# Seven products of fourteen chunks, one buffer for two sums, later transposes and a plain last store

**Profile.** One profiled execution on the slowest core, in us unless ns is written; L12 is line 12 of the kernel. 1 busy time (PEld: TensorE's weight loads), 2 busy tenths in 40 slices (PEclk: granted clock), 3 DMA queues, 4 the chain that ended last, 5 costly groups with the idle time before them and its releaser, 6 DMA issues.

```text
span 1303.3 us, 20308 instructions; the slowest of 8 cores (1295.4 to 1303.3 us)
## 1 busy us (share of the span) xinstructions
PE 1249.5 (96%) x6028; PEld 558.4 (43%) x6028; DVE 1055.5 (81%) x1459; ACT 817.2 (63%) x1298; POOL 276.7 (21%) x328
## 2 busy tenths in 40 slices
PE   3999999999999999999999999999999999999996
PEld 1444444444434344434444444444444444444442
DVE  6876787778777988988888898898988989889671
ACT  3778677874667757464664847657476574755640
POOL 3030022101212222312222131212312123121211
PEclk9999999999999999989999999999999999999999
DMA  9999399944696558657475565847568366583544
GB/s 288 327 304 309 117 292 316 295 130 151 200 243 136 115 114 142 123 100 131 93 134 107 93 122 102 154 91 123 118 109 157 82 123 118 112 142 63 90 69 60
DMA packets 258011, 198.50 MB, mean 152 GB/s; under 512 B 212336, under 2 KB 220528, under 8 KB 257648
## 3 DMA queue, kind: packets, MB, share of 16 engines
q0 software_dynamic: 36992, 118.51, 35.1%
q1 hardware_dynamic: 220912, 78.71, 30.7%
HBM read 105.96 MB, written 41.94 MB: 113 GB/s over the span
## 4 chain that ended last, share of the span: by engine, by line
PE 62%; DVE 18%; DVEq 5%; issue 5%; ACT 5%; DMA 4%; POOL 1%; SPq 0%; ACTq 0%; POOLq 0%
PE pp L1222 23%; PE pa L693 14%; PE pp L1230 11%; PE pp L1255 8%; PE pp L1237 4%; DVE u L891 3%; DVE ta L896 3%; ACT qx2o L1042 2%; DVE u L875 2%; DMA w2f<-wq 2%; DVE ks L515 1%; DVEq L517 1%; PE pp L1218 1%; PE pt L655 1%; DVE u L249 1%
## 5 line engine op out<-in xcount | busy, mean ns | idle before, releaser
L1222 PE MATMUL pp<-w1t,xf 128*128 128x512 fp8e4 x2048 | 456.0, 381 | 0.0
L693 PE MATMUL pa<-xrf,wqt 128*128 128x512 bf16 x1536 | 343.6, 384 | 5.6 <-DVE ks L515 2.9
L1222 PEld LDWEIGHTS pp<-w1t,xf 128*128 128x128 f16 x2048 | 195.8, 98 | 243.5 <-issue 18.6
L693 PEld LDWEIGHTS pa<-xrf,wqt 128*128 128x128 bf16 x1536 | 150.5, 99 | 186.1 <-issue 16.2
L1042 ACT ACTIVATE qx2o<-u,cst,st_s 128x1024 f16<-128x1024 f32 x128 | 151.3, 1228 | 75.2 <-DVEq L903 75.2
L1015 ACT ACTIVATE h<-pp,st_d 128x1024 bf16<-128x1024 f32 x128 | 140.9, 1101 | 80.8 <-PE pp L1222 79.1
L1255 PE MATMUL pp<-w2f,qx2f 128*128 128x512 fp8e4 x768 | 168.7, 382 | 7.1 <-DMA qx2f<-qx2o 4.7
L875 DVE SCALAR_TENSOR_TENSOR u<-h,ta,g 128x1024 f32<-128x1024 bf16 x128 | 160.9, 1309 | 10.0 <-ACT qx2o L1042 9.4
L1024 ACT ACTIVATE sqj<-h 128x1024 bf16<-128x1024 bf16 x128 | 135.3, 1057 | 18.9 <-ACT h L1015 0.4
L891 DVE SCALAR_TENSOR_TENSOR u<-u,ta,bl 128x4096 f32<-128x4096 f32 x32 | 143.5, 4484 | 2.8 <-issue 0.4
L896 DVE TENSOR_REDUCE ta<-u 128x1 f32<-128x4096 f32 x32 | 141.3, 4417 | 2.4 <-issue 0.4
(11 more groups left out here) (158 smaller groups left out, 1331.0 us busy)
## 6 DMA issues: line engine op xcount, KB each, us to landing
wst<-w POOLq DMA_DIRECT2D x44, 512.0 KB, 7.7
w2f<-w POOLq DMA_DIRECT2D x32, 512.0 KB, 13.2
out<-xb POOLq DMA_DIRECT2D x31, 512.0 KB, 4.1
xb<-x POOLq DMA_DIRECT2D x28, 512.0 KB, 4.9
xb<-x SPq DMA_DIRECT2D x27, 512.0 KB, 8.1
at_scr<-atb SPq DMA_DIRECT2D x16, 512.0 KB, 8.2
out<-of POOLq DMA_DIRECT2D x32, 256.0 KB, 5.8
out<-eab POOLq DMA_DIRECT2D x32, 256.0 KB, 5.7
```

The source lines that it names most:

```text
L693: mm = t.matmul(PS[3 * (s % 2) + q][:, :], WQT[:, 3 * j + q, c, :], XRF[:, i % 2, c, :], start=(c == 0), stop=(c == 7))
L1222: mm = t.matmul(o[2 * (q % 2) + h], XF1H[:, r, k, :], W1T[:, k, 1024 * q + 512 * h:1024 * q + 512 * (h + 1)], start=False, stop=(k == 7))
```

**Starting point.**

| What | Value |
|---|---|
| Median of 3 runs | 1304.38 us |
| Profiled execution, its own time | 1305.49 us |
| Span of the profiled core (of 8: 1295.4 to 1303.3) | 1303.3 us |
| TensorE busy | 1249.5 us (96%) |
| VectorE busy | 1055.5 us (81%) |
| ScalarE busy | 817.2 us (63%) |
| GpSimd busy | 276.7 us (21%) |
| Mean granted TensorE clock of the eight cores | 0.989 to 0.996 |
| From 1100 to 1200 us: TensorE, VectorE, ScalarE busy | 100.0, 87.4, 69.1 us |

**Reference program.**

```python
xn = layernorm(x)
# 1: q, kv, a = rmsnorm(xn) @ w_qkva.T ; a = sigmoid(a)
#    scan over rows: s[t] = a[t] * s[t-1] + kv[t] ; attn = q * s
# 2: h = layernorm(xn)*g1+b1 ; h = quant8(h) @ ternary(w1).T + b1
#    h = gelu(h)                                  # 4096 x 4096
#    h = layernorm(h)*g2+b2 ; ffn = quant8(h) @ ternary(w2).T + b2
out = x + attn + ffn
```

**Change tried.** KW grows from 12 to 14, which leaves 4 chunks for the direct part instead of 8. The fourth sum S4 is written into the buffer of S1; it is therefore formed later, after `affine(a)`, and waits for the product that reads S1 (step 5). The sums now need all four quarters of the odd tile. The transposes of x in stage A stand one or two products later, and ScalarE copies them out later. The last pair, which is plain, multiplies chunks 14 to 31 of tile 30's second half before tile 31, and its four quarters are added to x plus attention in SBUF by VectorE and stored by SyncE's queue, in place of a store and four accumulating DMAs. Some buffers are ordered anew, the weight sums go in pieces of 7 chunks, and near the start of stage B ScalarE's GELUs stand slightly otherwise.

```diff
-KW = 12
+KW = 14
+KT = 7
-AHEAD = ((3, 4), (1, 2), (2, 2), ...
+AHEAD = ((3, 4), (1, 3), (2, 2), ...
+LAST = ((30, 0), (31, 0), (30, 1), (31, 1))
@@ stage A, TensorE (the products after which a transpose follows)
                     if 1 <= i < NG - 1 and j == 5:
-                        turn = {0: (m0,), 2: (m0 + 1,)}
+                        turn = {2: (m0,)}
                     if 1 <= i < NG - 1 and j == 6:
-                        turn = {0: (m0 + 2,), 1: (m0 + 3,)}
+                        turn = {0: (m0 + 1,), 2: (m0 + 2,)}
+                    if 1 <= i < NG - 1 and j == 7:
+                        turn = {0: (m0 + 3,)}
@@ sums
-            SUM = S("sum", [128, 3, KW, 128], FP16)
+            SUM = S("sum", [128, 2, KW, 128], FP16)
-            S4 = SUM[:, 2, :, :]
+            S4 = SUM[:, 0, :, :]
                     v.tensor_tensor(S3, A11, A21, A.subtract).then_inc(s_sum, 1)
+
+                def sum4(P):
+
+                    v.wait_ge(s_m2, m2(P, 5))
                     v.drain()
                     v.tensor_tensor(S4, A12, S2, A.subtract).then_inc(s_sum, 1)
...
                     affine(a)
+                    if ND <= P < NP - 1:
+                        sum4(P)
                     scales(a)
@@ last pair: VectorE, SyncE, TensorE
+                def finish(n, half, bank, step):
+                    h = slice(512 * half, 512 * (half + 1))
+                    v.wait_ge(s_m2, m2(NP - 1, step))
+                    v.wait_ge(s_d2, n + 1)
+                    v.wait_ge(s_add, n + 1)
+                    v.scalar_tensor_tensor(XS[x_slot(n)][:, h], bank, ST_D2[:, n % 4:n % 4 + 1],
+                                           XS[x_slot(n)][:, h], A.mult, A.add).then_inc(s_fin, 1)
...
+                for k, (n, half) in enumerate(LAST):
+                    sync.wait_ge(s_fin, k + 1)
+                    h = slice(512 * half, 512 * (half + 1))
+                    sync.dma_start(rows(out_h, n)[:, h], XS[x_slot(n)][:, h]).then_inc(s_last, 16)
...
+                    if P == NP - 1:
+                        part(P, a, 0, 0, range(32), True, True).then_inc(s_m2, 1)
+                        part(P, c, 0, 1, range(KW, 32), True, False)
+                        part(P, b, 1, 0, range(32), True, True).then_inc(s_m2, 1)
+                        t.wait_ge(s_b12, KW // KT)
+                        part(P, c, 0, 1, range(KW), False, True).then_inc(s_m2, 1)
+                        part(P, e, 1, 1, range(32), True, True).then_inc(s_m2, 1)
                         return
```

More of the change, by code:

```diff
@@ L72 @@
 SUM_SLOT = (20, 46)
+LAST = ((30, 0), (31, 0), (30, 1), (31, 1))
 NP = NTL // 2
-KW = 12
+KW = 14
+KT = 7
 ND = 5
-AHEAD = ((3, 4), (1, 2), (2, 2), (2, 2), (2, 2), (2, 2))
+AHEAD = ((3, 4), (1, 3), (2, 2), (2, 2), (2, 2), (2, 2))
 STEADY = (1, 1)
@@ L197, in build_program @@
         s_xo = [SEM(f"s_xo{r}") for r in range(4)]
+        s_fin = SEM("s_fin")
+        s_last = SEM("s_last")
         s_g2l = SEM("s_g2l")
@@ L218, in build_program @@
         ST_E = SB("st_e", [128, 32], F32)
-        ST_S1 = SB("st_s1", [128, 32], F32)
-        ST_M1 = SB("st_m1", [128, 32], F32)
+        ST_S1 = SB("st_s1", [128, 4], F32)
+        ST_M1 = SB("st_m1", [128, 4], F32)
         ST_D1 = SB("st_d1", [128, 32], F32)
@@ L252, in ln1_scales @@
             v.drain()
-            v.tensor_scalar(ST_M1[:, n:n + 1], TL[:, 0:1], 1e-5, 1.0 / 127.0, A.max, A.mult)
+            v.tensor_scalar(ST_M1[:, n % 4:n % 4 + 1], TL[:, 0:1], 1e-5, 1.0 / 127.0, A.max, A.mult)
             v.drain()
-            v.reciprocal(ST_S1[:, n:n + 1], ST_M1[:, n:n + 1])
+            v.reciprocal(ST_S1[:, n % 4:n % 4 + 1], ST_M1[:, n % 4:n % 4 + 1])
             v.drain().then_inc(s_vd, 1)
@@ L272, in act_r1 @@
             sc.activation(Q1H[:, r, :], U1[:, :], ACT.Identity, bias=CST[:, 2:3],
-                          scale=ST_S1[:, n:n + 1]).then_inc(s_r1, 1)
-            sc.activation(QX1[:, r, 1024:1152:32], ST_S1[:, n:n + 1].to_broadcast([128, 4]), ACT.Copy,
+                          scale=ST_S1[:, n % 4:n % 4 + 1]).then_inc(s_r1, 1)
+            sc.activation(QX1[:, r, 1024:1152:32], ST_S1[:, n % 4:n % 4 + 1].to_broadcast([128, 4]), ACT.Copy,
                           scale=SW[:, 0:1]).then_inc(s_r1, 1)
-            sc.activation(ST_D1[:, n:n + 1], ST_M1[:, n:n + 1], ACT.Copy, scale=SW[:, 1:2]).then_inc(s_d1, 1)
+            sc.activation(ST_D1[:, n:n + 1], ST_M1[:, n % 4:n % 4 + 1], ACT.Copy, scale=SW[:, 1:2]).then_inc(s_d1, 1)
         def sp_xf(sync, n):
@@ L620, in a_scalar @@
                     sc.activation(AF[:, s % 2, :], PS[3 * (s % 2)][:, :], ACT.Sigmoid).then_inc(s_sig, 1)
-                    second_turn = s == 7 or (1 <= i < NG - 1 and j == 6)
-                    if second_turn:
+                    middle = 1 <= i < NG - 1
+                    if s == 7:
                         xr_out(m0 + 1)
+                    if middle and j == 6:
+                        xr_out(m0)
+                    if middle and j == 7:
+                        xr_out(m0 + 2)
+                        xr_out(m0 + 3)
                     if s >= 1:
                         atb(s - 1)
-                    if 1 <= i < NG - 1 and j == 5:
-                        xr_out(m0)
-                    if second_turn:
+                    if middle and j == 6:
+                        xr_out(m0 + 1)
+                    if s == 7:
                         xr_out(m0 + 2)
@@ L704, in build_program @@
             QX2F = S("qx2f", [128, 2, 32, 128], FP16)
-            U2 = S("u2", [128, H], F32)
             W2X = S("w2x", [128, 3, KW, 512], FP8)
             H1 = S("h1", [128, 7, D], BF16)
+            SUM = S("sum", [128, 2, KW, 128], FP16)
+            ATL = S("atl", [128, D], BF16)
+            OF = S("of", [128, 512], F32)
+            SQJ = S("sqj", [128, D], BF16)
             G2 = S("g2", [128, H], BF16)
             BL2 = S("bl2", [128, H], BF16)
-            SQJ = S("sqj", [128, D], BF16)
-            SUM = S("sum", [128, 3, KW, 128], FP16)
-            ATL = S("atl", [128, D], BF16)
+            U2 = S("u2", [128, H], F32)
             QX2O = S("qx2o", [128, H], FP16)
-            OF = S("of", [128, 512], F32)
             PP = [stB.enter_context(nc.psum_tensor(f"pp{b}", [128, 1024], F32)) for b in range(4)]
@@ L753, in add_store @@
                     g.tensor_tensor(XS[s], XS[s], ATL[:, :], A.add).then_inc(s_add, 1)
-                    g.wait_ge(s_add, n + 1)
-                    g.dma_start(rows(out_h, n), XS[s]).then_inc(s_xo[s], 16)
+                    if n < NTL - 2:
+                        g.wait_ge(s_add, n + 1)
+                        g.dma_start(rows(out_h, n), XS[s]).then_inc(s_xo[s], 16)
                 def next_x(n):
@@ L783, in b_gpsimd @@
                 add_store(3)
-                for P in range(NP):
+                for P in range(NP - 1):
                     a, b = 2 * P + 2, 2 * P + 3
[L786 to L802, removed]
-                        accumulate(2 * P, 0, s_of11, OF[:, :], s_acc11)
-                        accumulate(2 * P, 1, s_of12, EA, s_acc12)
+                    rsd(a)
+                    if P == 0:
+                        accumulate(2 * P, 0, s_of11, OF[:, :], s_acc11)
+                    if a + 2 < NTL:
+                        add_store(a + 2)
+                    if a + 5 < NTL:
+                        next_x(a + 5)
+                    if P >= 1:
+                        accumulate(2 * P, 0, s_of11, OF[:, :], s_acc11)
+                    rsd(b)
+                    if b + 2 < NTL:
+                        add_store(b + 2)
+                    accumulate(2 * P, 1, s_of12, EA, s_acc12)
+                    if b + 5 < NTL:
+                        next_x(b + 5)
                     accumulate(2 * P + 1, 0, s_of21, OF[:, :], s_acc21)
                     accumulate(2 * P + 1, 1, s_of22, EB, s_acc22)
[L807 to L810, removed]
+                g.wait_ge(s_acc11, 16 * (NP - 1))
+                g.wait_ge(s_acc12, 16 * (NP - 1))
+                g.wait_ge(s_acc21, 16 * (NP - 1))
+                g.wait_ge(s_acc22, 16 * (NP - 1))
             def b_sync(sync):
@@ L851, in b_sync @@
                     sp_qx2(2 * P + 3)
+                for k, (n, half) in enumerate(LAST):
+                    sync.wait_ge(s_fin, k + 1)
+                    h = slice(512 * half, 512 * (half + 1))
+                    sync.dma_start(rows(out_h, n)[:, h], XS[x_slot(n)][:, h]).then_inc(s_last, 16)
+                sync.wait_ge(s_last, 16 * 4)
             def b_vector(v):
@@ L912, in weight_sums @@
                 def weight_sums(out, x, y, done):
-                    for k in range(0, KW, 3):
-                        v.tensor_tensor(out[:, k:k + 3, :], x[:, k:k + 3, :], y[:, k:k + 3, :],
+                    for k in range(0, KW, KT):
+                        v.tensor_tensor(out[:, k:k + KT, :], x[:, k:k + KT, :], y[:, k:k + KT, :],
                                         A.subtract, saturate=False).then_inc(done, 1)
@@ L968, in b_vector @@
```

(32 more changed lines are left out.)

**Estimate beforehand.** The prediction took TensorE, busy 96% of the span, to bound the kernel. Its terms summed to 4.3+8+0+2 = 14 us, 1304.4 to 1290 us, 8 in 10 between 1281 and 1300.

**Outcome.** Change in run time: +0.8%.

The changed kernel takes 1315.43 us against 1304.0 us (medians of six runs each): ratio 1.008, 95% interval 1.0064 to 1.0095. It is slower by 0.8%, and the forecast was 1290. In some runs the cores of one die show a lower mean granted clock and take longer; the ratios here leave these runs out, the medians do not.

What follows compares the result with a forecast made beforehand.

Steps and rivals of the forecast that it cites:

- Ten pairs with two matmuls fewer each: In the ten Winograd pairs, 114 matmuls instead of 116 each; 20 go at 0.218 us: 4.3 us less.
- Later transposes of x: Transposes one or two products later cover most of TensorE's 7.7 us of waits for x: 8 us less, clock included.
- The wait for the fourth sum in pair 14: In the last two pairs, tile 31 comes 3 to 4 us later; 18 matmuls of tile 30 make up for it: about zero.
- The plain store: At the kernel's end, a plain store from SyncE instead of the accumulating transfers saves about 2 us.
- the way to the other side: In the ten pairs VectorE lacks slack before the fourth sum; TensorE stalls 2 to 3 us each, clock drops, near 1320 us.

**Why the prediction was wrong.**

**The main cause.** The change puts the fourth of VectorE's sums behind the even tile's affine step and lets it wait there for the product that reads the shared buffer. That step's end also releases an addition of 2.1 us on GpSimd. With the wait the addition starts first, and the sum ends 0.95 us after it, 3.2 us after the affine step, where as little as 1.3 pass if GpSimd is held back, in seven of ten pairs on the profiled core; in the other three the wait itself is longer (2.4 to 4.6 us). VectorE then delivers the odd tile's output late, TensorE waits for it in nine of ten pairs (15.0 us), in five of them runs on at the lower clock (8.70 us for 32 matmuls that take 7.01), and a pair followed through its chain of waits takes 57.95 us, where TensorE's own work is 53.96. The ten pairs took 539.3 us against 516.3 before. Forming the sum after the row maximum, clear of both, brought them to 517.0 and the time from 1315.4 to 1288.1 us. Keeping GpSimd from starting first, with the wait left in place, brought them to 523.8 and 1300.2 us. The same place without the wait cost nothing: at 12 chunks 1303.99 us against 1303.91 of the kernel before, beside a 0.9% loss with the wait and the shared buffer.

**Step by step.**

- *Ten pairs with two matmuls fewer each, 4.3 us less, counted in full since TensorE bounds the kernel.* The matmuls are right, "in full" is wrong. TensorE's own work in the ten pairs fell from 514.6 to 510.2 us, but with the misplaced sum they were far longer, and with it moved 14 chunks took 517.0 us where 12 chunks took 515.9. Of these 517.0 us 6.8 are not work: waits of 4.0 to 6.7 us for VectorE's output, on some cores with a lower clock behind. Whether they come from the fourth transposed quarter that the sums then need (VectorE waited 21.2 us in nine pairs for it, 5.7 in four before) or from the longer sums was not tried.
- *Later transposes of x, 8 us with the clock.* Right in size: the kernel came to pair 5 9.2 us earlier (743.3 to 734.1), 8.0 of it ahead of the first product of w1 (392.4 to 384.4). The waits for x went from 7.1 to 9.6 us on the eight cores to 2.4 to 5.1. The reordered GELUs lie in the stretch behind it, up to pair 5, and were not run alone.
- *The wait for the fourth sum in pair 14, made up by the 18 matmuls of tile 30: zero.* Right: VectorE waited 4.6 us there and TensorE's last pair took 32.4 us after 32.8. Without the wait it took 27.8.
- *The plain store, 2 us.* Right in kind and too small, with no row behind the 2 us: from the last matmul to the end 8.7 fell to 3.4 us, 5.3 less. The store lands in 2.0 us, and VectorE's 0.75 us stand ahead of it. The Trainium skill, in "DMA: Bandwidth & Descriptors", section Issuing engine by pattern, gives simple stores to SyncE and calls that path generally faster than GpSimd's; this trace agrees, 2.0 against 3.7 us for 256 KB, though the slower one also accumulates.
- *The failing step* is that the wait for the fourth sum was priced in pair 14 alone, and in the nine pairs ahead of it only as the way to the other side, held to be unlikely: VectorE has no slack there, TensorE stalls 2 to 3 us in each pair with the clock behind it, and the time ends near 1320 us. That way came in kind: TensorE waited 15.0 us for VectorE's output in nine pairs, 1.7 us each, and the time was 1315. That its figure is so near is in part luck, as 15.5 us of the loss went away when GpSimd was kept from starting first, and GpSimd stands nowhere in it. No row had given VectorE's slack, and its busy 87 us in 100 do not show it. The chain does: 28.15 us of TensorE's own, from the matmul that waits to the end of the product that reads the first sum; then 26.2 us of VectorE in a row, 1.25 of ScalarE among them, from the sum (at 1.09 us) to the output that TensorE waits for; and 0.28 between them. That is 54.66 us, 0.7 more than the 53.96 that TensorE needs. The longer sum adds 1.6, a fall of the clock 1.7, and 57.95 are reached. With the wait kept and the sum short again the fastest pairs took 54.65.

**What GpSimd has to do with it** was not foreseen at all. The Trainium skill, in "SBUF — State Buffer", section SBUF: two separate sides, says that VectorE and GpSimd share one pair of ports as an exclusive lock: of a VectorE instruction with two inputs in SBUF and a GpSimd one that reads SBUF, whichever starts first holds the pair for its whole length and the other is fully blocked. The traces agree in both directions: the sum, 1.09 us long by itself, ended 0.95 us after GpSimd's addition when it started 0.07 us behind it, and GpSimd's addition took 2.94 instead of 2.13 us when the sum started first.

**What to carry to other kernels.**

When an instruction is moved, look at what its neighbour's end releases on other engines: here a short VectorE operation that began 0.07 us behind a GpSimd operation ended only after it. Price a wait by the loop it lies in, from the consumer back to itself, against the consumer's own work in a turn (54.66 against 53.96 us here), not by the busy share of its engine. And before a buffer is shared to make room for larger blocks, compare the few matmuls gained (4.3 us here) with what the new wait can cost in all turns (the ten pairs took 23.0 us longer here).

**What had not been expected of the hardware.**

A difference of 0.07 us decides between 1.1 and 3.1 us (12 chunks). With no wait in the program the sum began 0.14 us after the affine step, 0.004 us ahead of GpSimd's addition, won, and ended 1.10 us after that step. With a wait in the program that had nothing left to hold it, it began 0.21 us after the step, lost, and ended 3.08 us after it.

A wait of 1.85 us on TensorE, at 1062 us of the changed kernel, was followed by a granted clock of 0.50 for about three microseconds, which began within 1 us after the matmuls had started again. Such a fall cost 8.70−7.01 = 1.7 us, nearly the wait once more. It does not follow each wait: of the nine of 0.8 to 2.3 us in the ten pairs four had none behind them, and one of these four, at 831 us, was of 1.85 us too.
